# Graph attention on one core: zero matmuls first, a reordered first step and last batch, and a last output tile in two halves

## What was changed

The ten transposes of the identity become seven matmuls of a zeroed tile, which VectorE clears. In the first step of the first projection all four high-by-high products come first, then the other two kinds. In the last batch the masked passes and one row-scale calculation come before the combines. The last output tile is made in two column halves, in two banks, each with its own residual, sums, normalisation and store, one store on SyncE's queue and one on ScalarE's.

```diff
-WARM_UP = 10
+WARM_UP = 7
...
+        def store_last_half(engine, h):
+
+            c = slice(h * (D // 2), (h + 1) * (D // 2))
+            engine.wait_ge(half_done, h + 1)
+            engine.dma_start(out_rows[B - 1][T - 1][:, c], y_last[:, T - 1, c]).then_inc(stored, 16)
...
-                store_rows(b + 1, y_last)
+                store_rows(b + 1, y_last, range(T - 1))
+                store_last_half(sp, 0)
...
+            pe.wait_ge(zeros_ready, 1)
+            for _ in range(WARM_UP):
+                nc.tensor.matmul(g_bank[0][:, 0:P], zeros[:, :], zeros[:, :], start=True, stop=True)
             pe.wait_ge(ident_ready, 1)
-
-
-            for _ in range(WARM_UP):
-                nc.tensor.transpose(g_bank[0][:, 0:P], ident[:, :], ident[:, :])
...
+            def start_zg_first():
+
+                xh, xl = (t[:, 0, :] for t in xT)
+                wh, wl = (t[:, 0, :] for t in wgT)
+                pe.wait_ge(start_hi, START.index(("wgT", 0)) + 1)
+                for i in range(T):
+                    nc.tensor.matmul(ring[i][:, :], wh[:, i * P:(i + 1) * P], xh, start=True, stop=False)
+                pe.wait_ge(start_evacuated, START.index(("xT", 0)) + 1)
+                for i in range(T):
+                    nc.tensor.matmul(ring[i][:, :], wh[:, i * P:(i + 1) * P], xl, start=False, stop=False)
+                pe.wait_ge(start_evacuated, START.index(("wgT", 0)) + 1)
+                for i in range(T):
+                    nc.tensor.matmul(ring[i][:, :], wl[:, i * P:(i + 1) * P], xh, start=False, stop=False)
...
-            start_zg_step(0)
+            start_zg_first()
...
+                def aggregate_halves(self, db, i, parity):
...
+                    banks = self.begin(("out", db, i)), g_bank[0]
...
+                    for h in range(2):
+                        c = slice(h * (D // 2), (h + 1) * (D // 2))
+                        product(banks[h][:, c], lambda k: tuple(t[:, k, :] for t in kT_i),
+                                lambda k: tuple(t[:, k, c] for t in u[parity])).then_inc(half_ready, 1)
...
-                for i in range(T):
+                for i in range(T - 1):
                     s.aggregate(1, i, 1)
                     if i + 2 < T:
                         s.transpose_k(1, i + 2)
+                s.aggregate_halves(1, T - 1, 1)
...
+                store_last_half(act, 1)
...
+            nc.vector.memset(zeros[:, :], 0.0).then_inc(zeros_ready, 1)
...
                 s.mask_al(1, 0)
-                s.scale_of_al(1, end=1)
+                s.mask_al(1, 1)
+                s.lo("u", 1, 1, u[1])
+                s.mask_al(1, 2)
+                s.mask_al(1, 3)
+                s.lo("u", 1, 2, u[1])
+                s.scale_of_al(1)
                 s.combine(1, 0)
-                s.lo("u", 1, 1, u[1])
-                s.mask_al(1, 1)
-                s.mask_al(1, 2)
+                s.combine(1, 1)
                 s.row_sums(0, 2)
-                s.lo("u", 1, 2, u[1])
-                s.mask_al(1, 3)
-                s.scale_of_al(1, first=1, earlier=1)
-                s.combine(1, 1)
+                s.lo("u", 1, 3, u[1])
                 s.combine(1, 2)
-                s.lo("u", 1, 3, u[1])
                 s.lo("kT", 1, 0, kT)
                 s.combine(1, 3)
...
-                for i in range(T):
+                for i in range(T - 1):
                     s.residual(1, i)
                     s.row_sums(1, i)
...
-                s.normalise(1, T - 1)
+                s.residual_half(1, 0)
+                s.normalise(1, T - 2)
+                s.row_sums_half(1, 0)
+                s.residual_half(1, 1)
+                s.row_sums_half(1, 1)
+                s.statistics_of_halves(1)
+                for h in range(2):
+                    s.normalise_half(1, h)
```

More of the change, by code:

```diff
@@ L141, in graph_attention @@
         ident = sb("ident", [P, P])
+        zeros = sb("zeros", [P, P])
         diag_out = sb("diag_out", [P, T, P], mybir.dt.bfloat16)
@@ L155, in graph_attention @@
         bn = sb("bn", [P, T, 6])
+        bn_halves = sb("bn_halves", [P, 2, 6])
         mv = sb("mv", [P, T, 2])
@@ L182, in graph_attention @@
         ident_cleared, ident_ready, mask_ready = sem("ident_cleared"), sem("ident_ready"), sem("mask_ready")
+        zeros_ready = sem("zeros_ready")
         neg_half_ready, scalar_exps, scalar_step = sem("neg_half_ready"), sem("scalar_exps"), sem("scalar_step")
@@ L201, in graph_attention @@
         DEG_G, DEG_ALL = 3, 7
+        half_ready, half_added, half_done = sem("half_ready"), sem("half_added"), sem("half_done")
         bn_written, moments, var_ready, rstd_ready, y_done = (
@@ L252, in load_blocks, with store_rows @@
                                  blocks[a]).then_inc(loaded, 16)
-            def store_rows(b, rows=y):
-                for i in range(T):
+            def store_rows(b, rows=y, row_tiles=range(T)):
+                for i in row_tiles:
                     sp.wait_ge(y_done, b * T + (i + 1))
@@ L312, in last_two @@
                 store_rows(b)
-                store_rows(b + 1, y_last)
+                store_rows(b + 1, y_last, range(T - 1))
+                store_last_half(sp, 0)
             all_batches(sp, batch, last_two)
-            sp.wait_ge(stored, 16 * T * B)
+            sp.wait_ge(stored, 16 * (T * B + 1))
         @block.tensor
@@ L497, in aggregate @@
                         .then_inc(stream_ready, 1)
+                def aggregate_halves(self, db, i, parity):
+                    banks = self.begin(("out", db, i)), g_bank[0]
+                    pe.wait_ge(evacuated, self.stream.upto(("kT", db, i)))
+                    pe.wait_ge(al_masked, (self.b + db) * T + T)
+                    kT_i = [t[:, i, :].rearrange("p (k n) -> p k n", n=P) for t in kT]
+                    for h in range(2):
+                        c = slice(h * (D // 2), (h + 1) * (D // 2))
+                        product(banks[h][:, c], lambda k: tuple(t[:, k, :] for t in kT_i),
+                                lambda k: tuple(t[:, k, c] for t in u[parity])).then_inc(half_ready, 1)
             def batch(b, parity, stream):
@@ L907, in mask_al, with scale_of_al @@
                         op0=ALU.max, op1=ALU.mult, accum_out=sum_l[:, i:i + 1]).then_inc(al_masked, 1)
[L909 to L915, removed]
+                def scale_of_al(self, db):
+                    dve.wait_ge(al_masked, self.rows(db, T - 1))
+                    step = (self.b + db) * DEG_ALL
+                    nc.vector.tensor_tensor(deg[:, 2, :], sum_l[:, :], r[:, :], ALU.mult).then_inc(deg_step, 1)
                     dve.wait_ge(deg_step, step + 4)
-                    nc.vector.tensor_scalar_max(deg[:, 3, c], deg[:, 2, c], EPS_DEG).then_inc(deg_step, 1)
+                    nc.vector.tensor_scalar_max(deg[:, 3, :], deg[:, 2, :], EPS_DEG).then_inc(deg_step, 1)
                     dve.wait_ge(deg_step, step + 5)
-                    nc.vector.reciprocal(deg[:, 4, c], deg[:, 3, c]).then_inc(deg_step, 1)
+                    nc.vector.reciprocal(deg[:, 4, :], deg[:, 3, :]).then_inc(deg_step, 1)
                     dve.wait_ge(deg_step, step + 6)
-                    nc.vector.scalar_tensor_tensor(out=scale_l[:, c], in0=deg[:, 4, c], scalar=w_l, in1=r[:, c],
+                    nc.vector.scalar_tensor_tensor(out=scale_l[:, :], in0=deg[:, 4, :], scalar=w_l, in1=r[:, :],
                                                    op0=ALU.mult, op1=ALU.mult).then_inc(deg_step, 1)
@@ L979, in normalise, with half, residual_half, row_sums_half @@
                                             ALU.subtract, ALU.mult).then_inc(y_done, 1)
+                def half(self, db, h):
+                    return self.y(db)[:, T - 1, h * (D // 2):(h + 1) * (D // 2)]
+                def residual_half(self, db, h):
+                    bank = (ring[self.stream.bank(("out", db, T - 1))], g_bank[0])[h]
+                    dve.wait_ge(half_ready, h + 1)
+                    nc.vector.tensor_tensor(self.half(db, h), bank[:, h * (D // 2):(h + 1) * (D // 2)],
+                                            self.half(db, h), ALU.add).then_inc(half_added, 1)
+                def row_sums_half(self, db, h):
+                    dve.wait_ge(half_added, h + 1)
+                    nc.vector.bn_stats(bn_halves[:, h, :], self.half(db, h)).then_inc(bn_written, 1)
+                def statistics_of_halves(self, db):
+                    i = T - 1
+                    dve.wait_ge(bn_written, self.rows(db, i) + 1)
+                    nc.vector.bn_aggr(mv[:, i, :], bn_halves[:, :, :]).then_inc(moments, 1)
+                    dve.wait_ge(moments, self.rows(db, i))
+                    nc.vector.tensor_scalar_add(var_eps[:, i:i + 1], mv[:, i, 1:2], EPS_LN).then_inc(var_ready, 1)
+                def normalise_half(self, db, h):
+                    i = T - 1
+                    dve.wait_ge(rstd_ready, self.rows(db, i))
```

(2 more changed lines are left out.)

## The program it belongs to

```python
z_l, z_g, v = (jnp.einsum('bnd,ed->bne', h, W) for W in (W_lang, W_grav, W_V))
zn  = z_l / jnp.maximum(norm(z_l), EPS)
A_l = jnp.maximum(zn @ zn.T, 0.0) * not_eye
A_g = jnp.exp(-jnp.maximum(sq + sq.T - 2 * z_g @ z_g.T, 0.0) / (2 * sigma**2)) * not_eye
K   = w_l * rownorm(A_l * adj) + (1 - w_l) * rownorm(A_g * adj)
out = layernorm(h + (K @ v) @ W_O.T)
```

## Where the time went without the edit

| | before |
|---|---|
| time, median of 3 runs | 969.12 us (967.76 to 969.14) |
| profiled execution, its own time | 971.3 us |
| profiled execution, span | 969.6 us |
| PE busy | 956.4 us (99%) |
| VectorE (DVE) busy | 699.6 us (72%) |
| ScalarE (ACT) busy | 323.6 us (33%) |
| GpSimd (POOL) busy | 146.3 us (15%) |
| chain that ended last | PE 90%, DVE 5%, DMA 3%, issue 1% |
| granted TensorE clock | 0.999 |

### Profiler output for the unedited kernel

How to read it: one execution, slowest core, us unless ns; L and a number is a source line. 1 busy time by engine, 2 the same in 40 slices (tenths; PEclk the granted TensorE clock), 3 DMA queues, 4 the chain that set the end, 5 groups by cost and what they waited for, 6 DMA issues and landing times.

```text
span 969.6 us, 13226 instructions
## 1 busy us (share of the span) xinstructions
PE 956.4 (99%) x4802; PEld 827.4 (85%) x4802; DVE 699.6 (72%) x1954; ACT 323.6 (33%) x632; POOL 146.3 (15%) x155
## 2 busy tenths in 40 slices
PE   9999999999999999999999999999999999999997
PEld 7888888988888888888888889888888988889885
DVE  4567768767785777858677786777858767685588
ACT  5333243232422423243232432423233232432331
POOL 2002120021200212110021200212101121200231
PEclk9999999999999999999999999999999999999999
DMA  8322353442534434353442534434344442533001
GB/s 218 86 61 80 100 144 101 114 154 86 120 109 114 147 101 119 108 141 99 120 143 81 136 105 119 146 98 122 107 114 126 120 131 93 136 98 120 1 23 66
DMA packets 215872, 106.78 MB, mean 110 GB/s; under 512 B 140544, under 2 KB 187648, under 8 KB 215808
## 3 DMA queue, kind: packets, MB, share of 16 engines
q1 hardware_dynamic: 189504, 92.04, 34.1%
q10 hardware_dynamic: 26304, 13.90, 4.9%
HBM read 63.44 MB, written 42.47 MB: 109 GB/s over the span
## 4 chain that ended last, share of the span: by engine, by line
PE 90%; DVE 5%; DMA 3%; issue 1%; ACT 0%; POOL 0%; ACTq 0%; POOLq 0%; SPq 0%; DVEq 0%
PE ring L333 22%; PE ring L334 22%; PE ring L335 22%; PE g_bank L333 8%; PE g_bank L335 8%; PE g_bank L334 8%; DMA off<-off_turned 1%; DMA off_turned<-off 1%; DMA k_turned<-ag 1%; PE g_bank L328 1%; DVE al L928 1%; DVE al L905 0%; DVE bn L966 0%; DVE kT_lo L761 0%; DMA y<-in_x_dram 0%
## 5 line engine op out<-in xcount | busy, mean ns | idle before, releaser
L747 DVE TENSOR_TENSOR zg_lo<-ring,zg_hi 128x512 fp32r<-128x512 f32 x64 | 43.9, 690 | 103.3 <-ACT zg_hi L575 103.2
L1180 POOL TENSOR_TENSOR rstd<-var_eps,neg_half 128x1 f32<-128x1 f32 x64 | 41.5, 650 | 416.7 <-DVE var_eps L974 416.7
L333 PE MATMUL ring<-xT_hi,wgT_hi 128*128 128x512 f32 x256 | 102.0, 398 | 0.0
L333 PE MATMUL ring<-xT_hi,wlT_hi 128*128 128x512 f32 x256 | 101.1, 395 | 0.0
L334 PE MATMUL ring<-xT_lo,wgT_hi 128*128 128x512 f32 x256 | 100.1, 391 | 0.0
L335 PE MATMUL ring<-xT_hi,wgT_lo 128*128 128x512 f32 x256 | 99.8, 390 | 0.0
L334 PE MATMUL ring<-xT_lo,wlT_hi 128*128 128x512 f32 x256 | 99.7, 390 | 0.0
L335 PE MATMUL ring<-xT_hi,wlT_lo 128*128 128x512 f32 x256 | 99.7, 390 | 0.0
L333 PE MATMUL ring<-wvo_hi,xT_hi 128*128 128x512 f32 x256 | 99.7, 389 | 0.0
L335 PE MATMUL ring<-wvo_hi,xT_lo 128*128 128x512 f32 x256 | 99.6, 389 | 0.0
L334 PE MATMUL ring<-wvo_lo,xT_hi 128*128 128x512 f32 x256 | 99.6, 389 | 0.0
(11 more groups left out here) (126 smaller groups left out, 2211.9 us busy)
## 6 DMA issues: line engine op xcount, KB each, us to landing
xb<-in_x_dram SPq DMA_DIRECT2D x60, 256.0 KB, 4.6
out_dram<-y SPq DMA_DIRECT2D x60, 256.0 KB, 2.0
k_turned<-ag SPq DMA_DIRECT2D x56, 256.0 KB, 2.5
y<-in_x_dram SPq DMA_DIRECT2D x14, 1024.0 KB, 7.1
off_turned<-off SPq DMA_DIRECT2D x28, 384.0 KB, 2.3
al<-k_turned SPq DMA_DIRECT2D x112, 64.0 KB, 2.3
al<-k_turned ACTq DMA_DIRECT2D x112, 64.0 KB, 2.6
off<-off_turned SPq DMA_DIRECT2D x56, 96.0 KB, 2.4
```

The costliest lines, as they stand in the source:

```text
L333: nc.tensor.matmul(psum, lh, rh, start=k == 0, stop=False)
L747: nc.vector.tensor_tensor(pair[1][:, i, :], bank[:, :], pair[0][:, i, :].bitcast(F32), ALU.subtract).then_inc(evacuated, 1)
L1180: nc.gpsimd.tensor_tensor(rstd[:, i:i + 1], var_eps[:, i:i + 1], neg_half[:, 0:1], ALU.pow)\
```

## A guess before measuring

PE was taken to set the time almost everywhere, busy 956.4 of 969.6 us, so gains could come only where it idles or runs slowly. The terms -0.6 - 0.5 + 0.2 made -0.9 us: 968.2 us, range 966.7 to 969.4.

## On the chip

Change in run time: -0.27%.

| | before | after |
|---|---|---|
| time, median of 7 runs | 967.76 us (967.47 to 969.60) | 965.78 us (964.87 to 966.31) |
| profiled execution, its own time | 971.3 us | 965.84 us |
| profiled execution, span | 969.6 us | 963.8 us |

The ratio of after to before is 0.9973, 95% interval 0.9963 to 0.9983: faster by 1.6 to 3.6 us. The median of before was 969.12 us in its first three runs and is 967.76 us in seven. The profiled execution of before is one of its longest, so the 5.8 us between the two spans overstate the change, and what follows takes them apart.

A forecast was written before the change was run, and what follows sets the result against it.

The forecast's parts named there:

- -0.6 - 0.5 + 0.2: Whole kernel: 0.6 us gained at the start, 0.5 gained at the last batch's hole, 0.2 lost in the tail.
- three edited places: The start, one hole in the last batch, and the tail after the last matmul, where PE idles or runs slowly.
- The start: Before the first product: zeros start about 0.6 us earlier, transposes shrink by up to 0.9 us; 0.6 us gain taken.
- The row that carried the term: Start profile: four real transposes take 1.10 us near 6 us, 0.60 at 10.58, so PE's higher level comes in between.
- The remark that the new product order gains little by itself: First projection: high products first gain little alone, since PE doesn't wait there now; no size given.
- The hole in the last batch: PE's 1.00 us wait for kT_lo at 951.56 us: degree arithmetic done once, faster first combine, net gain about 0.5 us.
- The slip: Last batch: first combine, behind three masked passes and two splits, ends at 947.2; transpose at 946.75 slips about 0.45 us.
- The tail: After the last matmul: last statistics perhaps 0.3 us later, two stores give back part; 0.2 us lost.
- The feared order: Tail: previous tile's normalisation moves ahead of the half sums, waits for its 0.77 us power; last statistics perhaps 0.3 us later.
- The feared way to slower: Start: zeros end well before x, PE idles over 1 us, higher level later; with tail's loss about 970.5 us; slower 0.06.

## Afterwards

### Why the prediction was wrong

The prediction was 968.2 us, 0.9 us under the 969.12 us of the three runs it started from, inside a range of 966.7 to 969.4. It came to 965.78 us. The direction was right, the size was not.

**The main cause of the measured gain was left out.** The sum was "-0.6 - 0.5 + 0.2": it added up three edited places and took for granted that the fourteen batches between them stay as they are. They don't. In each of these batches blocks of the Gram matrices are stored to a tensor in DRAM, `off_turned`, and loaded back turned; VectorE makes the exponents from them, and TensorE (PE in the profile) waits for the exponents when the blocks come late. The profile of before showed three such waits, 4.2 us in all and the largest of PE's waits; the prediction, which looked for the places where PE idles, passed them over.

Seven matmuls of zeros and the wait for the zeros are nine more instructions for TensorE than ten transposes of the identity, and this moves the 16 KB transfers of its instructions against the round trip through `off_turned`. With the old count such a transfer starts 1.0 to 2.1 us after the issue of the store near 702 us and 1.9 to 2.0 us after that of the loads near 470 us, and PE stops 0.6 to 1.6 us in each of the two batches, in each of four traces; with nine more instructions it comes at least 1.1 us earlier against them, and in each of four traces neither wait is there. Nine instructions that do nothing, put into the kernel before, took 1.4 us off (966.63 against 967.99 us, ratio 0.9984, interval 0.9975 to 0.9992). The new start (zeros and reordered first step) with its count brought back to the old one, by four wider matmuls of zeros in place of seven and waits that are over, gained nothing (968.21 against 967.99 us, ratio 1.0006, interval 0.9997 to 1.0015), where the new start as it is gained 2.3 us (966.66 against 968.92 us). So the count is shown as the cause by adding it alone and by taking it alone away. That it acts through the transfers rests on where they stand in the traces.

The Trainium skill, "Runtime: NRT & Kernel Launch", section "Instruction fetch mechanics", says that an engine's instructions are refilled in 16 KiB blocks by a DMA queue of the sequencer's own, at a cost that is mostly hidden. The traces agree on the blocks (38 packets and 0.62 MB on one instruction queue in the page before). Hidden the cost was not here: PE waited for exponents whose blocks had come late, as when the store near 702 us took 4.1 to 4.8 us in place of 2.3.

**The start: 0.6 us gained was the term, and its own work gave too little to measure.** With the instruction count held, the whole new start gained at most 0.3 us by the interval above. The row that carried the term, transposes of 1.10 us near 6 us in the profile of before, is one draw of several. The same group with the same old start took 0.66 us in the run with only the last-batch order changed, and 1.12 us with only the two halves changed. The granted clock reads 1.00 there throughout; the transposes, which follow each other by 0.21 us and then by 0.11, show the two levels, 1.2 and 2.4 GHz. In the trace's clock records the higher one begins at 7.89, 5.97 and 6.94 us in three executions with the unchanged start, at 4.90 with the nine instructions that do nothing ahead of it, at 6.36, 6.58 and 4.96 us with the seven zeros, and at 4.46 with four wider ones. The Trainium skill, "TensorE: Matmul & The Clock Gate", Part 1, says that the moment varies from run to run, and these records agree. Up to the hsq transpose of the first batch (in which TensorE turns half squared norms) the zeros stand at 64.15 to 64.35 us, the transposes of the identity at 64.25 with the nine instructions and at 64.57, 64.60 and 65.51 without. The last holds a wait of 0.43 us for kT_lo, of which one piece took 2.24 us there, having begun after GpSimd's pass over the mask had, and 0.69 us in the seven other traces, where it began first. The remark that the new product order gains little by itself was not tested alone.

**The hole in the last batch: 0.5 us gained was the term, 0.78 us it measured.** The new order of the masked passes and combines was to cost one transpose of K 0.45 us and save more at a wait of 1.00 us for kT_lo. The slip was 0.46 us (the transpose stands 4.50 us earlier than in before, where the r transpose of the last batch, in which TensorE turns reciprocal norms, stands 4.96 earlier). What was too small is the other side: the whole wait of 1.00 us went. The 0.78 us are read in one execution, with this edit alone, from the r transpose to the first matmul of the last batch's aggregation (13.06 against 13.84 us). In time this edit alone is not distinguishable from before (968.55 us, ratio 0.9997, interval 0.9987 to 1.0006), as 0.78 us lies inside the interval. With the 1.4 us of the nine instructions it makes 2.2 us, an estimate near the 1.98 us between the medians.

**The tail: 0.2 us lost was the term, nothing it measured.** With the halves alone the end took 31.81 us as against 31.85 from the r transpose, and 968.70 us in all (ratio 0.9998, interval 0.9989 to 1.0007). The feared order was there: the second half's residual started 0.75 us after PE's last matmul, and the last variance came 0.26 us later than in before, 0.3 having been forecast. But the last power, now without a normalisation beside it, took 0.54 us instead of 0.78, and each half's store landed in 1.7 to 1.8 us instead of 2.0.

**The base.** Before measured 969.12 us in the three runs that the prediction started from, 967.76 in the seven beside the result, 968.92 in 25 and 967.99 in 21 beside the experiments. Of the 2.4 us by which 968.2 missed, about 1.4 came with the base and 1.1 with the gain. The feared way to slower, an idle TensorE between zeros and x, did not happen: the seven zeros took 3.35 us in 14 rows, and half as many rows would have ended about 1.7 us earlier, by estimate.

What stays open: the new start alone gained about 1 us more in time than the nine instructions alone, with intervals that overlap. The wait near 303 us is there in four of eight traces, one with the old count and three with the new; there too the store before it took 4.3 to 4.8 us with an instruction transfer 1.07 to 2.37 us after its issue, against 2.9 us with the transfer 2.37 to 2.45 us after it, but what puts a kernel on one side or the other there was not isolated. Which part of a DMA engine the two transfers share is not shown. That the transfers are TensorE's is inferred: they moved when its stream alone was lengthened.

### What to carry to other kernels

Where an engine runs at 99% and a DMA round trip has little time to spare (here about 1 us, by estimate: a store 1.8 to 2.5 us late stopped PE for 0.8 to 1.6 us), an edit that only changes the number of instructions ahead of it can move the time by more than the edit's own work; compare the waits batch by batch in both traces before crediting the edit. To learn what an edit is worth by itself, hold the instruction count with waits that are already over, or add the count alone. And a profile of one execution, with rows that depend on when the clock rises, is one draw: of two more profiles with the same start, one gave another row.

### What the runs showed of the hardware that had not been expected

A store of 384 KB that takes 2.3 us took 4.1 to 4.8 us when an instruction transfer of 16 KB started 1.0 to 2.1 us after its issue near 702 us, and 2.4 to 2.8 us when the transfer started 0.35 to 0.44 us ahead of it. The trace's small closing packets show one of 16 still missing 3 us after the issue.

A plain matmul of 128 x 128 float32 zeros is two rows, where a transpose of the same tile is one: seven of them took 3.35 us at the lower clock level, ten transposes 2.40 us. GpSimd's power of one column took 0.54 us at the end of the kernel after and 0.77 to 0.78 us with a VectorE normalisation beside it; in all eight traces the 30 with such a normalisation beside them took 0.65 to 0.78 us, 354 of the others 0.54 to 0.55 and 128 beside other VectorE work 0.92.
